# Attention and quantised feed-forward on eight cores: two banks behind the attention, magnitudes and means on other engines, new orders

## The edit

Six uses that went through `bankM` in the order of `BESIDE` now stand in `TAIL` and alternate between `o_ps` (bank 6) and `bankM` (bank 7); `("gu", 1, 1)` is multiplied ahead of the output projections of tiles 2 and 3, and `("th", 0, 1)` is turned ahead of `pv(31)`. The means of tiles 2 and 3 are taken off by ScalarE, which writes mean minus x; the last pass multiplies by +1 in place of -1. Seven magnitudes are computed by VectorE with two `tensor_scalar` operations each: those of weight pieces 2 to 5, of x in tile 0, and of both parts of h in tile 0. Two bias additions for the first k and q go from ScalarE to VectorE, some squares and copies change between these engines, and all engines' orders are new.

```diff
-              ("tq", 1), ("gu", 1, 0), ("th", 0, 0), ("th", 0, 1), ("dn", 0), ("gu", 1, 1), ("gu", 1, 2), ("th", 1, 0), ("th", 1, 1),
-              ("dn", 1)]
+              ("tq", 1), ("gu", 1, 0), ("th", 0, 1), ("th", 0, 0)]
+    TAIL = {("dn", 0): (6, None), ("gu", 1, 1): (7, None), ("gu", 1, 2): (6, ("dn", 0)), ("th", 1, 0): (7, ("gu", 1, 1)),
+            ("th", 1, 1): (6, ("gu", 1, 2)), ("dn", 1): (6, ("th", 1, 1)), ...
+    CENTRED = (2, 3,)
+    BY_VECTOR = {("h", 0, 0), ("h", 0, 1), ("w", 2), ("w", 3), ("w", 4), ("w", 5), ("x", 0)}
...
+            def centred_here(t):
+                act.wait_ge(mv2_ready, t + 1)
+                nc.scalar.activation(xq[:, t, :], x2[:, t, :], ACT.Identity, bias=mv2[:, t, 0:1], scale=-1.0).then_inc(centred_by_scalar[t], 1)
...
+            def magnitude(name, m, v):
+                behind(name)
+                chained(name, nc.vector.tensor_scalar(m.bitcast(i32), v.bitcast(i32), 0x7F800000, None, ALU.bitwise_and))
+                behind(name)
+                chained(name, nc.vector.tensor_scalar(m, m, 1.0, MAGIC, ALU.max, ALU.mult))
... ScalarE's order during and behind the attention
-            q_square(0, 1)
-            q_square(1, 1)
-            w_magn(2)
-            w_magn(3)
-            x_magn(0)
-            w_magn(4)
-            w_magn(5)
+            gate(1, 0)
             exp(30, 0)
-            h_magn(0, 0)
-            h_magn(0, 1)
             exp(30, 1)
             exp(31, 0)
             exp(31, 1)
-            gate(1, 0)
+            keep_turned(eng, 0, 1)
             keep_turned(eng, 0, 0)
+            gate(1, 1)
+            centred_here(2)
+            centred_here(3)
             x_magn(2)
+            gate(1, 2)
+            keep_xq(eng, 2)
             x_magn(3)
-            gate(1, 1)
-            keep_xq(eng, 2)
-            gate(1, 2)
... TensorE's order behind the attention
+            beside("th", 0, 1)
             pv(31)
             beside("th", 0, 0)
+            tail("gu", 1, 1)
             first_projection(2)
+            tail("op", 2)
             first_projection(3)
-            beside("th", 0, 1)
-            tail("op", 2)
             tail("op", 3)
-            beside("dn", 0)
-            beside("gu", 1, 1)
+            tail("dn", 0)
+            tail("gu", 1, 2)
             tail("tq", 2)
-            beside("gu", 1, 2)
             tail("gu", 2, 0)
```

More of the change, by code:

```diff
@@ L167, in build @@
             sem(n) for n in ("mv2_ready", "rstd2_ready", "rscale_ready", "x_scaled", "x_magnitude", "xq_ready", "x2_centred", "eps2_added"))
+        centred_by_scalar = {t: sem(f"centred_by_scalar{t}") for t in CENTRED}
         gate_done, h_scaled, h_magnitude, hq_ready = (sem(n) for n in ("gate_done", "h_scaled", "h_magnitude", "hq_ready"))
@@ L275, in biased, with squared, k00_square, k1_square @@
             return nc.vector.tensor_scalar(dst, src, bias, None, ALU.add)
+        def squared(eng, dst, src):
+            if eng is nc.scalar:
+                return nc.scalar.activation(dst, src, ACT.Square)
+            return nc.vector.tensor_tensor(dst, src, src, ALU.mult)
+        def k00_square(eng):
+            eng.wait_ge(k_high[0][0], 1)
+            squared(eng, ksq[:, 0, :], th[:, 0, :].bitcast(f32)).then_inc(k_squared[0][0], 1)
+        def k1_square(eng, h):
+            eng.wait_ge(k_high[1][h], 1)
+            if h == 0:
+                filled(eng, ("nk", 0, 0))
+            else:
+                eng.wait_ge(nk01_filled, 1)
+            squared(eng, ksq[:, h, :], th[:, h, :].bitcast(f32)).then_inc(k_squared[1][h], 1)
+        def q0_square(eng, a):
+            eng.wait_ge(q0_high[a], 1)
+            squared(eng, qsq[:, a, :], qh[:, 0, a, :].bitcast(f32)).then_inc(q0_squared[a], 1)
+        def q_square(eng, m, hf):
+            eng.wait_ge(q_high[m, hf], 1)
+            before = {(1, 0): (0, 0), (0, 1): (1, 0), (1, 1): (0, 1)}[m, hf]
+            filled(eng, ("nq",) + before)
+            squared(eng, qsq[:, 0, :], tqh[:].bitcast(f32)).then_inc(q_squared[m, hf], 1)
         def keep_xt0(eng, c):
@@ L547, in gate @@
                 else:
-                    act.wait_ge(beside_filled, max(BI["th", t - 2, 0], BI["th", t - 2, 1]) + 1)
+                    for i in range(2):
+                        filled(act, ("th", t - 2, i))
                     nc.scalar.activation(hg, bank[:, 0:n], ACT.Silu).then_inc(gate_done, 1)
-            k0_high_of(eng, 0)
-            k0_square(1)
+            k00_square(eng)
+            k01_square()
+            keep_xt0(eng, 0)
+            keep_xt0(eng, 1)
             k0_high_of(eng, 1)
-            keep_xt0(eng, 1)
-            k0_square(0)
+            q0_square(eng, 0)
             q0_high_of(eng, 1)
-            q0_square(1)
-            q0_high_of(eng, 0)
-            q0_square(0)
+            q0_square(eng, 1)
             exp(0, 0)
@@ L729, in pass_of, with w_magnitude_here, x_magnitude_here, h_magnitude_here @@
                     return nc.vector.scalar_tensor_tensor(v, m, MAGN, v, ALU.max, ALU.subtract)
-                return nc.vector.scalar_tensor_tensor(blocks_of(v), blocks_of(v), -1.0, each(sc), ALU.mult, ALU.mult)
+                return nc.vector.scalar_tensor_tensor(blocks_of(v), blocks_of(v), sign, each(sc), ALU.mult, ALU.mult)
+            def magnitude(name, m, v):
[3 more added lines that the diff above has]
+                chained(name, nc.vector.tensor_scalar(m, m, 1.0, MAGIC, ALU.max, ALU.mult))
+            def w_magnitude_here(k):
+                if k >= 2:
+                    dve.wait_ge(w_taken, k - 1)
+                raw = piece(k)[2]
+                magnitude(("w", k), qm[:, k % 2, 0:raw.shape[1]], raw)
+            def x_magnitude_here(t):
+                magnitude(("x", t), qx[:, t % 2, :], xq[:, t, :])
+            def h_magnitude_here(t, i):
+                lo, hi = parts_of(t)[i]
+                magnitude(("h", t, i), qt[:, t % 2, lo:hi], hid[:, t % 2, lo:hi])
             def weight(k, step):
@@ L735, in weight @@
                     dve.wait_ge(wgu_loaded[k] if k < NWP else wd_loaded[k - NWP], 16)
-                elif step == 4:
-                    dve.wait_ge(w_magnitude, k + 1)
+                elif step == 4 and k in W_SCALAR:
+                    dve.wait_ge(w_magnitude, W_SCALAR.index(k) + 1)
                 elif step == 6:
@@ L745, in weight @@
                 ins = pass_of(step, raw, qm[:, k % 2, 0:raw.shape[1]], wsc[:, b:b + nb], wrs[:, b:b + nb], (1.0 / 6.0, UNTIE))
-                if step == 3:
+                if step == 3 and k in W_SCALAR:
                     ins.then_inc(w_scaled, 1)
@@ L756, in x_round @@
                     dve.wait_ge(rscale_ready, t + 1)
-                if step == 4:
-                    dve.wait_ge(x_magnitude, t + 1)
+                if step == 4 and t in X_SCALAR:
+                    dve.wait_ge(x_magnitude, X_SCALAR.index(t) + 1)
+                elif step == 0 and t in CENTRED:
+                    dve.wait_ge(centred_by_scalar[t], 1)
                 elif step == 0:
-                    dve.wait_ge(x2_centred, t + 1)
+                    dve.wait_ge(x2_centred, [u for u in range(TT) if u not in CENTRED].index(t) + 1)
                 else:
                     behind(("x", t))
-                ins = pass_of(step, xq[:, t, :], qx[:, t % 2, :], qsc[:, t, 0:nb], qrs[:, t, 0:nb], (rscale[:, t, 0:1], rscale[:, t, 1:2]))
-                if step == 3:
+                ins = pass_of(step, xq[:, t, :], qx[:, t % 2, :], qsc[:, t, 0:nb], qrs[:, t, 0:nb], (rscale[:, t, 0:1], rscale[:, t, 1:2]), 1.0 if t in CENTRED else -1.0)
+                if step == 3 and t in X_SCALAR:
                     ins.then_inc(x_scaled, 1)
@@ L777, in h_round @@
                             evacuated(dve, ("gu", t, ch))
-                elif step == 4:
-                    dve.wait_ge(h_magnitude, h_rank(t, i))
+                elif step == 4 and (t, i) in H_SCALAR:
+                    dve.wait_ge(h_magnitude, H_SCALAR.index((t, i)) + 1)
                 else:
@@ L782, in h_round @@
                 ins = pass_of(step, hid[:, t % 2, lo:hi], qt[:, t % 2, lo:hi], qsc[:, t, bs], qrs[:, t, bs], (1.0 / 6.0, UNTIE))
-                if step == 3:
+                if step == 3 and (t, i) in H_SCALAR:
                     ins.then_inc(h_scaled, 1)
@@ L928, in hidden_gate @@
                 dve.wait_ge(gate_done, gate_rank(t, ch))
-                chained(("gate", t, ch), nc.vector.scalar_tensor_tensor(hg, hg, 1.0, bankM[:, 0:n], ALU.add, ALU.mult))
+                chained(("gate", t, ch), nc.vector.scalar_tensor_tensor(hg, hg, 1.0, bank_of(("gu", t, ch))[:, 0:n], ALU.add, ALU.mult))
             def hidden(t, ch):
@@ L955, in _ @@
             scaled(0)
+            k0_high_of(eng, 0)
             k0_rest_of(0)
-            keep_xt0(eng, 0)
+            peak(("nk", 0, 0))
+            peak(("nk", 0, 1))
             k0_rest_of(1)
+            q0_high_of(eng, 0)
             keep_v(3)
-            peak(("nk", 0, 1))
             weight(0, 0)
```

(260 more changed lines are left out.)

146 lines of the change are left out of this document (66 added, 80 removed), and 11 rows, old and new, of tables (BESIDE, TAIL).

## What the kernel has to compute

```python
# per core: x 512 x 256, ctx 1024 x 256, mask 512 x 1024; 16 heads of 16
x = x + xattn(layernorm(x), ctx, ctx, mask, w_q, b_q, w_k, b_k, w_v, b_v, w_o, b_o)
x = x + ffn(layernorm(x), w_gate, w_up, w_down)

def fp4_quant_dequant(x):            # blocks of 16 along the last dimension
    scale = jnp.maximum(jnp.max(jnp.abs(xb), axis=-1, keepdims=True) / 6.0, 1e-12)
    xn = xb / scale
    q = _GRID[jnp.searchsorted(_MID, jnp.abs(xn))] * jnp.sign(xn) * scale

def ffn(x, w_gate, w_up, w_down):    # inner width 704; every operand is quantised
    gate = fp4_linear(x, w_gate)
    y = fp4_linear(x, w_up)
    h = jax.nn.silu(gate) * y
    return fp4_linear(h, w_down)
```

## Where the time went without the edit

| | |
|---|---|
| median of 3 runs | 143.03 us (142.54 to 143.06) |
| the profiled execution's own time | 142.01 us |
| its span, slowest core (core 6) | 140.3 us, granted clock 0.980 |
| spans of the other cores | 137.1 to 139.8 us |
| TensorE matmul busy | 124.2 us (89%) |
| VectorE busy | 106.6 us (76%) |
| ScalarE busy | 96.5 us (69%) |
| exponentials, 64 of 128 x 1024 | 67.1 us, mean 1,127 ns |

### One profiled run, no edit

The page is one execution under the profiler, slowest core; times in us unless marked ns, Lnnn a source line. Parts: engine busy times, 40 slices in busy tenths (PEclk is TensorE's granted clock), DMA queues, the critical chain, the costliest instruction groups (busy, mean ns, idle before and its releaser), DMA issues.

```text
span 140.3 us, 3309 instructions; the slowest of 8 cores (137.1 to 140.3 us)
## 1 busy us (share of the span) xinstructions
PE 124.2 (89%) x1281; PEld 71.3 (51%) x1281; DVE 106.6 (76%) x278; ACT 96.5 (69%) x135; POOL 12.0 (9%) x36
## 2 busy tenths in 40 slices
PE   6759999799998998897998899999999869999970
PEld 2346664445654653454653454545457334457750
DVE  2025777598888584468999988989888999999940
ACT  0404717979996999999999999999940227653400
POOL 4021000000373000000002120000001400000000
PEclk9968999999999999999999999999999999999996
DMA  4795979965446023143600000000000100000021
GB/s 134 143 278 178 164 258 301 313 213 136 117 99 262 2 56 74 25 113 83 257 5 0 5 0 0 5 0 7 0 0 0 40 0 0 0 5 2 0 82 44
DMA packets 7539, 11.93 MB, mean 85 GB/s; under 512 B 1120, under 2 KB 4448, under 8 KB 7520
## 3 DMA queue, kind: packets, MB, share of 16 engines
q1 hardware_dynamic: 6656, 10.62, 26.9%
q10 hardware_dynamic: 864, 1.05, 2.7%
HBM read 7.47 MB, written 0.52 MB: 57 GB/s over the span
## 4 chain that ended last, share of the span: by engine, by line
PE 45%; ACT 13%; DVE 12%; DMA 11%; SPq 10%; issue 5%; POOL 2%; DVEq 0%; ACTq 0%; POOLq 0%
PE score L1314 18%; PE o_ps L1314 13%; PE bankM L1314 12%; ACT prob L517 12%; DMA xres<-x 10%; SPq L355 4%; SPq L346 3%; SPq L337 2%; DMA ql<-tql 1%; DVE stat L793 1%; PE score L1352 1%; ACT mask_in L522 1%; DVE tql L828 1%; DVE tqh L275 1%; DVE xq L725 1%
## 5 line engine op out<-in xcount | busy, mean ns | idle before, releaser
L517 ACT ACTIVATE prob<-score,bsh 128x1024 f32<-128x1024 f32 x64 | 67.1, 1127 | 6.1 <-DVE bsh L857 3.8
L1314 PE MATMUL o_ps<-prob,v_aug 128*17 128x256 f32 x512 | 32.9, 381 | 1.4 <-ACT prob L517 1.4
L1314 PE MATMUL score<-qh,kS 32*128 32x256 f32 x256 | 20.1, 328 | 1.5 <-ACT prob L517 1.1
L1314 PEld LDWEIGHTS score<-qh,kS 32*128 32x128 f32 x256 | 12.3, 182 | 14.6 <-ACT prob L517 10.9
L1314 PEld LDWEIGHTS o_ps<-prob,v_aug 128*17 128x17 f32 x512 | 12.7, 97 | 13.5 <-ACT prob L517 2.7
L1314 PE MATMUL score<-ql,kS 32*128 32x256 f32 x256 | 16.7, 275 | 0.0
L1314 PEld LDWEIGHTS score<-ql,kS 32*128 32x128 f32 x256 | 12.5, 184 | 0.0
L1314 PE MATMUL bankM<-wguT,xqT 128*128 128x512 f32 (+1 forms) x24 | 11.1, 583 | 0.9 <-DVE xq L945 0.6
L1314 PE MATMUL score<-wguT,xqT 128*128 128x512 f32 (+1 forms) x20 | 8.8, 571 | 0.0
L793 DVE BATCH_NORM_STATS2 stat<-xres 128x6 f32<-128x256 f32 x4 | 1.5, 417 | 8.2 <-DMA xres<-x 8.2
L1314 PE MATMUL score<-cT,wk 128*128 128x256 f32 x16 | 5.4, 495 | 2.5 <-DMA cT<-ctx 2.5
(11 more groups left out here) (167 smaller groups left out, 220.5 us busy)
## 6 DMA issues: line engine op xcount, KB each, us to landing
mask_in<-mask SPq DMA_DIRECT2D x4, 512.0 KB, 4.4
wgu_raw<-w_gate_up SPq DMA_DIRECT2D x4, 352.0 KB, 5.6
kS<-th SPq DMA_DIRECT2D x8, 128.0 KB, 3.1
kS<-tl SPq DMA_DIRECT2D x8, 128.0 KB, 3.7
wd_raw<-w_down SPq DMA_DIRECT2D x2, 384.0 KB, 9.0
qh<-tqh SPq DMA_DIRECT2D x12, 64.0 KB, 2.2
ql<-tql SPq DMA_DIRECT2D x12, 64.0 KB, 2.1
wq<-w_q SPq DMA_DIRECT2D x2, 257.0 KB, 6.6
```

The costliest lines, as they stand in the source:

```text
L517: nc.scalar.activation(prob[:, t % NPROB, 2 * p:2 * p + 2, :], score[:, u:u + 2, :], ACT.Exp, scale=SCALE, bias=bsh[:, hf, m, 2 * a + p:2 ...
L1314: return nc.tensor.matmul(out, lhsT, rhs, start=start, stop=stop, skip_group_check=shared)
```

## Forecast, written ahead of the run

The prediction took ScalarE to set the pace from 60 to about 79 us, then mostly TensorE to 104 us. 143.0 - 1.3 - 1.2 = 140.5 us, with 0.2 us for new waits 140.7 us, range 138.4 to 143.4.

## Measured

Run time went down by 0.9%.

The changed kernel took 141.52 us (141.23 to 141.76) beside 142.59 us (142.48 to 143.06) for the kernel before, five runs each: a ratio of 0.991, 95% interval 0.989 to 0.994. Timed again beside other runs of the kernel before it gave 141.87 us beside 142.72 us, a ratio of 0.995 (0.991 to 0.998). So it is faster by a little, 0.2 to 1.1% over both; forecast were 1.6%.

The account below looks back on a forecast made before the run.

Parts of the forecast that it names:

- ScalarE sets the pace to about 79 us, TensorE from there to 104; only what is taken off ahead of that counts.: Attention, 60 to 104 us: ScalarE's removed work counts fully only ahead of TensorE's stretch, an estimated 2.5 us of it.
- 1.3 us gained in the attention.: Attention: of an estimated 2.5 us taken off ScalarE ahead of TensorE's stretch, part becomes waiting and 1.3 us are gained.
- VectorE had room earlier, its 6 us are carried.: Attention: seven magnitudes add some 6 us at the most to VectorE, which had more room earlier; weights are pulled forward.
- The rival named for the other side: During the attention VectorE, with 6 us more work, delivers weights and shifts late, TensorE waits: 144.5 us; chance of slower 0.13.
- Behind the attention 1.2 us.: Behind the attention: two banks put 1.56 us of tile 1 ahead, projections held up 0.6 us, VectorE relieved; 1.2 us gained.

## Looking back

### Why the prediction was right in its direction and too large in its size

Forecast were 140.7 us from 143.0, range 138.4 to 143.4; measured were 141.52 us beside 142.59. The main cause of the gain is that ScalarE, which sets the pace up to the handover to TensorE at set 24 of 32, lost the magnitudes of four weight pieces: with these four put back into the changed kernel it took 143.87 us, 2.0 to 2.4 us more, 1.17 us of it between sets 8 and 16 and 1.46 us between sets 16 and 24. The rest of the change, taken by itself, costs: that same run is 1.0% slower than the kernel before, and most of that, by an estimate from the start's length (0.9 us of 1.4), is the one instruction at the start that is told of below. And so do the four magnitudes by themselves: put on VectorE in the old order they made the kernel before 2.1% slower. Neither half gains alone. That VectorE can carry the magnitudes because its order was laid out for them is what the two runs suggest; which of its moves does it was not tried.

- *ScalarE sets the pace to about 79 us, TensorE from there to 104; only what is taken off ahead of that counts.* Right. The three magnitudes of x and h, 1.44 us of ScalarE's work at and behind the handover, cost 0.3 us by the stages when put back, all of it ahead of set 24.
- *1.3 us gained in the attention.* Mis-sized, though with the right sign: from the first exponential to the last pv it shrank by 0.7 us on the median core (81.90 to 81.20). Sets 8 to 24 gave 2.7 us; sets 0 to 8 took 0.3 us more, and 1.4 us more were spent from set 24 on, for which the forecast had no term. The orders and traces show what lies there: the first gate and up product, 1.91 us, began at 82.75 us, 0.8 us ahead of set 24's exponentials (83.51), in the kernel before, and at 83.81, behind them (81.85), in the changed one; and 0.48 us of turning tile 0 now stand ahead of the last pv. The 0.8 and the 0.48 us make up most of the 1.4; that was read from the traces, and not tried by itself.
- *VectorE had room earlier, its 6 us are carried.* Right for the changed order only, and it was 4.1 us more work in all. The rival named for the other side, VectorE late and TensorE behind it at 144.5 us, is what the magnitudes do in the old order (145.39 us, 2.1% slower).
- *Behind the attention 1.2 us.* Mis-sized: 0.32 us (32.25 to 31.93). From the first x2 (x plus the projected attention) to the end the part did shrink by 1.38 us, but x2 begins 1.06 us later, where I had put 0.6. The step that failed was to count the 1.56 us product as freed: TensorE's second bank moved it, but VectorE's work sets that part. With the two means of 0.34 us each put back on VectorE it grew by 0.76 us. VectorE's busy time fell by 1.2 us, yet its idle time grew by 0.9 us: ahead of x2 it now stands 1.41 us for ScalarE's gate of tile 1. The two stages, last pv to last product on core 5, before and after (third entry: VectorE):

```profile
100.94:133.19 32.25, 30.06 (x116) 18.36 (x116) 29.74 (x100) 12.01 (x32) 2.08 (x6) 1.00 0.04 13
```

```profile
102.59:134.52 31.93, 29.58 (x113) 17.99 (x113) 28.54 (x97) 12.21 (x33) 2.14 (x6) 1.00 0.02 7
```

  Putting the projections first again won the 1.06 us back and lost 1.4 behind it (32.28 us): the hold-up had filled a wait of TensorE, which without it was 1.22 us long and with it 0.57. The second bank by itself was not taken back, so its own worth is not shown.
- *The start was left out.* The prediction had no term for it. The first exponential came 0.6 to 0.8 us later, because VectorE rounds the first half of k behind the normalisation of x, and so behind x's load. With that one instruction back on ScalarE the kernel took 140.55 us, 1.5% under the kernel before. That is about as much as the 0.8 us between the forecast and the measured time. The Trainium skill, PSUM — Partial Sum Buffer, Engine vs sequencer instructions, calls the queues of ScalarE and VectorE strict FIFO; the traces agree: in the changed kernel `th`, that half of k, began at 11.69 us, right behind `xn`, the normalised x, at 11.04, and with it on ScalarE at 9.70, ahead of `xn` at 10.61.
- *Nor was there a term for TensorE's clock.* In sets 16 to 24 it fell to half on three of eight cores of the changed kernel, the slowest among them, which took 19.5 us there in place of 18.1, and on one of eight when it was profiled again; in the kernel before it fell there on none. What a run without such a fall would take was not measured.

### What to carry to other kernels

Where two engines hand the pace over to each other, price a moved operation by the stage it leaves and by the order it enters: the same four magnitudes were worth 2.0 to 2.4 us of gain in one order and a loss of 2.1% in another. Before an operation moves to another in-order engine, look at what stands ahead of it there: one instruction behind a load cost 0.7 to 0.9% here. And a second bank that lets a product start early is worth less than the product's length where another engine sets the pace: here the part behind the attention fell by 0.3 us, where 1.2 us had been counted. Look for the engine that works without a gap in that stretch, and for the wait that an early product can fill.

### What the runs showed of the hardware that was not expected

A two-operation magnitude is cheaper on VectorE than its element count suggests: 0.49 to 0.53 us for each `tensor_scalar` of 704 columns, beside 0.87 us for a pass with two tensor sources of the same width. The Trainium skill, VectorE: DVE Perf Modes, What auto-detection actually checks, lets an operation with one source and its destination in SBUF, and outer dimensions that are both even or equal, run in a mode of two elements a cycle, and these rows agree.

TensorE's granted clock fell to half (1.2 of 2.4 GHz) for some microseconds on some cores and not on others of the same execution. Changed kernel, core 3, in stretches of 2 us (last entries: clock, DMA share, GB/s):

```profile
64.00:66.00 2.00, 1.09 (x29) 0.82 (x22) 1.97 (x8) 2.00 (x3) 0.00 (x0) 1.00 0.95 348
66.00:68.00 2.00, 2.00 (x20) 1.05 (x16) 1.83 (x4) 2.00 (x3) 0.00 (x0) 0.66 0.40 160
68.00:70.00 2.00, 2.00 (x20) 0.70 (x16) 2.00 (x4) 1.51 (x3) 0.00 (x0) 0.50 0.03 8
```

It came behind a stretch in which TensorE was busy for 1.09 of 2 us, and sets 16 to 24 took 19.5 instead of 18.1 us there. Core 5 had the same 1.09 us and kept its clock. With the means of tiles 2 and 3 back on VectorE five of eight cores fell likewise behind the attention, core 7 as follows, its one long wait first:

```profile
111.49 2.41 PE L1361 MATMUL o_ps<-wguT,xqT 128*128 128x384 f32 x4 [1.70 <-DVE xq L982]
```

```profile
110.00:112.00 2.00, 0.51 (x2) 0.38 (x3) 2.00 (x9) 0.42 (x1) 0.78 (x3) 1.00 0.00 0
112.00:114.00 2.00, 2.00 (x6) 0.92 (x4) 1.56 (x5) 0.06 (x1) 0.00 (x0) 0.51 0.20 70
```

The part behind the attention then took 33.9 to 35.6 us instead of 32.7. In the changed kernel the same wait is 0.95 us, and behind it none of the 16 cores of two profiled executions fell. So the two means on ScalarE took 0.76 us off that part and, in the executions profiled, a fall of the clock with it. Over seven profiled executions of the changed kernel and its variants 15 of 56 cores fell in sets 16 to 24; over two with the old order none of 16, although with the four weight magnitudes on VectorE there TensorE was busy for only 0.91 of 2 us. Why one core falls and its neighbour doesn't stays open.
